# AdaLN feed-forward with routed LoRA on one NeuronCore: the last two tiles in another order, tile 31 in two bands of 324 columns, and ScalarE as a second issuer of stores

## The chip, the cores and the metric

The kernel runs on one core of one Trainium2 chip. The metric is the device time of one execution in microseconds (us). The program is written by hand, engine by engine, with semaphores: no scheduler orders it.

## The reference

`x` holds 128 samples of 32 channels by 512 values, 4096 rows in all. A small network turns each sample's condition vector into softmax weights over eight experts, which mix eight 32x32 channel matrices (and eight biases) into one matrix per sample. The result goes through a base linear layer and through eight LoRA experts that a sparsemax router weights, and is added to `x`:

```
agg_w = einsum('bk,koi->boi', att, weight);  agg_b = att @ bias_k
u = einsum('boi,bih->boh', agg_w, x) + agg_b[:, :, None]
base_out = einsum('bsd,od->bso', u, W_base) + b_base
weights = sparsemax(einsum('bsd,ed->bse', u, W_router) + b_router)
h = einsum('bsd,edr->bser', u, lora_A)
return x + base_out + einsum('bser,bse,ero->bso', h, weights, lora_B)
```

Everything is float32. The products with `W_base`, `lora_A`, `W_router` and `lora_B` are made of three matmuls in the type fp32r: high by high, high by low, low by high part.

## The kernel before

The 4096 rows are 32 tiles of 128 rows. SBUF holds all of them (`xs`), with a matrix per tile (`mixm`) that mixes the channels of its four samples. A prologue computes these matrices; then TensorE (PE) goes through the tiles, and the other engines follow it.

For a tile t, in the order of the data:

- **mix** (L483 to L490): PE transposes and mixes in one, `xs` against `mixm`, into a PSUM bank `ps_y` of its parity. ScalarE (ACT) rounds it to `y_hi` (`hi_y`, L242), VectorE (DVE) subtracts for `y_lo` (`lo_y`, L360).
- **project** (L492 to L501): 24 matmuls of 324 columns. A weight row has 648 columns: two halves of 256 base columns, 64 LoRA columns and 4 router columns (HALF = 324, BH = 256). Each half goes to a PSUM bank of the tile's output pair `ps_out(t)`. Four chunks of the contraction, three products and two halves make 24.
- **route** (L375 to L400, DVE): nine small instructions that turn the router's columns into sparsemax weights and multiply the LoRA columns by them, giving `g`. It starts when the tile's projection is complete (`proj_mm`).
- **transpose_g** (L503, PE) turns `g` into PSUM, ACT rounds it to `gT_hi` (`hi_gT`, L256), DVE subtracts for `gT_lo` (`lo_gT`, L370).
- **lora_out** (L514, PE): six matmuls of 256 columns (L510) add the LoRA output to the base columns. `finish` (L402, DVE) adds the sum to `xs`, and SyncE (SP) stores the tile (`store`, L164).
- Beside that the residual gets the two bias terms: ACT makes `ab_row(t)` (`scale_csum`, L250) and GpSimd (POOL) makes two additions of 128x512 (`residual`, L200; L207 and L210). `finish` waits for them.

PE interleaves tiles by hand (L529 to L547): twelve matmuls of project(t), transpose_g(t-1), eight more, lora_out(t-1), the last four, then mix(t+2). On ACT a round of the loop (L298 to L308) has hi_y(t+2), hi_gT(t), then scale_csum(t+1), and scale_csum(t+1) stands behind hi_gT(t), which waits for PE's transposition.

The end differs, because nothing follows tile 31. PE first makes its 136 LoRA and router columns (12 matmuls, L552), then its 512 base columns in 24 matmuls of 256 columns (`base`, L556 to L561), and puts between these transpose_g(30), lora_out(30) and transpose_g(31). The LoRA of tile 31 comes last, in two halves:

```python
            transpose_g(LAST, ps_gT_last, start=True)
            base(14, 6 * C)
            pe.wait_ge(gT_lo_done, TILES)
            for h in range(2):
                lora_half(LAST, h).then_inc(half_mm, 1)
```

DVE adds each half (L434), and SP stores it (L188). All DMAs of the kernel are issued by SP.

## Time and profile before

| | |
|---|---|
| median of 3 runs | 186.52 us (186.14 to 186.87) |
| the profiled execution: its own time | 186.46 us |
| the profiled execution: span of the trace | 184.6 us |
| TensorE matmul busy (PE) | 180.1 us, 98% of the span |
| TensorE weight load busy (PEld) | 176.0 us, 95% |
| VectorE (DVE), GpSimd (POOL), ScalarE (ACT) busy | 107.8, 95.1 and 60.0 us |
| DMA | 19.42 MB, 105 GB/s on average |

The span runs from the first instruction to the last event in the trace; the execution's own time has 1.86 us around it. Records of PE overlap, since a matmul is issued while the one before drains, so the pace of PE is read from the distance between starts. "PEld" is the loading of the stationary operand. "SPq" is SP issuing a DMA.

### The profile page before, as it was taken

To read this page: it belongs to the slowest core of one execution; us is meant where nothing else is said; L and a number is where in the kernel's file an instruction comes from. 1 tells how busy PE (TensorE), PEld (TensorE's weight loads), DVE (VectorE), ACT (ScalarE), POOL (GpSimd) and SP (SyncE) were. 2 spreads that over 40 slices of the span, in tenths; PEclk is the share of its full clock that TensorE was granted. 3 is DMA by queue.
4 is the path that set the end of the run, shared out by engine and by line. 5 is a ranking of instruction groups with operands and counts; after the bars stand their busy time and mean duration, and the time that the engine had idled before them with its cause. 6 is when DMAs were issued, how large, how long until landed. Compare 5 with 4: busy or idle time off the path is not lost.

```text
span 184.6 us, 3417 instructions
## 1 busy us (share of the span) xinstructions
PE 180.1 (98%) x1288; PEld 176.0 (95%) x1288; DVE 107.8 (58%) x386; ACT 60.0 (32%) x125; POOL 95.1 (52%) x81
## 2 busy tenths in 40 slices
PE   7999999999999999999999999999999999999993
PEld 6688999999999999999999999999999999999992
DVE  2587877765645546656454466554545665545473
ACT  3855455431331333213313332133233322322320
POOL 8595944445554434455544444555444455554453
PEclk9999999999999999999999999999999999999999
DMA  6989999311110111111001111110011111100113
GB/s 173 378 302 399 388 387 387 111 57 57 57 44 16 57 59 60 57 59 60 36 21 57 60 57 57 57 60 30 27 60 59 57 57 60 57 24 33 60 57 114
DMA packets 10543, 19.42 MB, mean 105 GB/s; under 512 B 1176, under 2 KB 1688, under 8 KB 10528
## 3 DMA queue, kind: packets, MB, share of 16 engines
q1 hardware_dynamic: 10528, 19.21, 28.3%
...
q14 instruction: 5, 0.04, 0.1%
...
## 4 chain that ended last, share of the span: by engine, by line
PE 96%; POOL 1%; POOLq 1%; ACT 0%; issue 0%; DVE 0%; DVEq 0%
PE ps_o L499 58%; PE ps_y L484 15%; PE ps_o L510 11%; PE ps_o L446 3%; PE ps_o L505 2%; PE ps_o L440 1%; PE ps_o L472 1%; POOLq L45 1%; POOL xs L207 1%; PE ps_y L552 1%; PE ps_o L525 1%; PE ps_o L480 1%; PE ps_o L560 1%; PE ps_y L454 0%; PE ps_y L457 0%; ACT ab_row L253 0%
## 5 line engine op out<-in xcount | busy, mean ns | idle before, releaser
L207 POOL TENSOR_TENSOR xs<-xs,ab_row 128x512 f32<-128x512 f32 x32 | 41.2, 1288 | 77.4 <-ACT ab_row L253 77.4
L499 PE MATMUL ps_o<-proj_hi,y_hi 128*128 128x324 f32 x240 | 60.3, 333 | 0.0
L499 PE MATMUL ps_o<-proj_lo,y_hi 128*128 128x324 f32 x240 | 55.3, 312 | 0.0
L499 PE MATMUL ps_o<-proj_hi,y_lo 128*128 128x324 f32 x240 | 55.1, 310 | 0.0
L210 POOL TENSOR_TENSOR xs<-xs,b_base 128x512 f32<-128x512 f32 x32 | 41.0, 1282 | 4.6
L405 DVE TENSOR_TENSOR xs<-ps_o,xs 128x512 f32<-128x512 f32 x31 | 21.4, 691 | 36.9 <-PE ps_o L510 36.9
L244 ACT CAST y_hi<-ps_y 128x512 fp32r<-128x512 f32 x31 | 18.2, 586 | 70.2 <-PE ps_y L484 70.2
L499 PEld LDWEIGHTS ps_o<-proj_hi,y_lo 128*128 128x128 f32 x240 | 40.6, 188 | 0.0
L499 PEld LDWEIGHTS ps_o<-proj_lo,y_hi 128*128 128x128 f32 x240 | 39.4, 188 | 0.0
L499 PEld LDWEIGHTS ps_o<-proj_hi,y_hi 128*128 128x128 f32 x240 | 38.2, 189 | 0.2
L484 PE MATMUL ps_y<-mixm,xs 128*128 128x128 f32 x248 | 32.7, 275 | 0.0
L484 PEld LDWEIGHTS ps_y<-mixm,xs 128*128 128x128 f32 x248 | 31.2, 191 | 0.6 <-issue 0.5
L253 ACT ACTIVATE ab_row<-csum,abias 128x512 f32<-128x512 f32 x32 | 23.2, 726 | 0.1
L372 DVE TENSOR_TENSOR gT_lo<-ps_o,gT_hi 128x128 fp32r<-128x128 f32 x31 | 9.0, 292 | 24.4 <-ACT gT_hi L258 24.4
L258 ACT CAST gT_hi<-ps_o 128x128 fp32r<-128x128 f32 x31 | 8.2, 265 | 42.9 <-PE ps_o L505 42.9
L362 DVE TENSOR_TENSOR y_lo<-ps_y,y_hi 128x512 fp32r<-128x512 f32 x31 | 21.2, 684 | 0.4 <-ACT y_hi L244 0.4
L510 PE MATMUL ps_o<-lb_hi,gT_hi 128*128 128x256 f32 x64 | 18.0, 282 | 0.0
L510 PE MATMUL ps_o<-lb_lo,gT_hi 128*128 128x256 f32 x64 | 18.0, 281 | 0.0
L510 PE MATMUL ps_o<-lb_hi,gT_lo 128*128 128x256 f32 x64 | 18.0, 281 | 0.0
L510 PEld LDWEIGHTS ps_o<-lb_hi,gT_lo 128*128 128x128 f32 x64 | 12.2, 191 | 0.0
L510 PEld LDWEIGHTS ps_o<-lb_hi,gT_hi 128*128 128x128 f32 x64 | 12.0, 188 | 0.2 <-DVE gT_lo L372 0.2
L510 PEld LDWEIGHTS ps_o<-lb_lo,gT_hi 128*128 128x128 f32 x64 | 12.0, 188 | 0.0
...
## 6 DMA issues: line engine op xcount, KB each, us to landing
...
```

Of the source, the lines that this page charges most:

```text
L207: nc.gpsimd.tensor_tensor(xs[:, t, :], xs[:, t, :], ab_row[:, t % 2, :], ALU.add).then_inc(x_ab_done, 1)
L210: nc.gpsimd.tensor_tensor(xs[:, t, :], xs[:, t, :], b_base[:, :], ALU.add).then_inc(x_sum_done, 1)
L244: nc.scalar.copy(y_hi[:, t % 2, :, :], ps_y(t % 2)).then_inc(y_hi_done, 1)
L253: nc.scalar.activation(ab_row[:, t % 2, :].rearrange("p (h n) -> p h n", h=2), csum[:, :, 0:BH], ACT.Copy, scale=abias[:, t, :]).then_inc( ...
L258: nc.scalar.copy(gT_hi[:, t % 2, :], ps).then_inc(gT_hi_done, 1)
L362: nc.vector.tensor_tensor(y_lo[:, t % 2, :, :], ps_y(t % 2), y_hi[:, t % 2, :, :].bitcast(F32), ALU.subtract).then_inc(y_lo_done, 1)
L372: nc.vector.tensor_tensor(gT_lo[:, t % 2, :], ps, gT_hi[:, t % 2, :].bitcast(F32), ALU.subtract).then_inc(gT_lo_done, 1)
L405: nc.vector.tensor_tensor(xs[:, t, :].rearrange("p (h n) -> p h n", h=2), ps_out(t)[:, :, 0:BH], xs[:, t, :].rearrange("p (h n) -> p h n", ...
L446: mm = nc.tensor.matmul(ps_out(0)[:, h, 0:HALF], proj_raw[:, c, 2 * HALF:], proj_raw[:, c, h * HALF:(h + 1) * HALF], start=(c == 0), stop= ...
L484: return nc.tensor.matmul(ps[:, c, :], xs[:, t, c * P:(c + 1) * P], mixm[:, t, :], start=True, stop=True)
L499: mm = nc.tensor.matmul(ps_out(t)[:, h, 0:HALF], a[:, t % 2, c, :], b[:, c, h, :], start=(m < 2), stop=(m >= 6 * C - 2), skip_group_check= ...
L510: mm = nc.tensor.matmul(ps_out(t)[:, h, 0:BH], a[:, t % 2, :], b[:, h * BH:(h + 1) * BH], start=False, stop=(n == 2), skip_group_check=True)
```

## The change

- **Column order of the weights.** The first half stays base, LoRA, router; the second becomes LoRA, router, base. So the 136 small columns lie together in the middle of the 648. In PSUM the first half of a tile now begins at column 68, so that the base columns are 68 to 323 of both banks and the small columns follow on from one bank to the next. `g`'s transposition and route's scratch change banks. `csum` is laid out accordingly.
- **Tile 31 in two bands.** Instead of 12 matmuls of 136 columns and 24 of 256 it has 24 of 324: a middle band (the 136 small columns and 94 base columns on either side) in 12, and an outer band (162 base columns at either end) in 12.
- **Order of the end on PE.** After twelve matmuls of project(30) and transpose_g(29) come the middle band of tile 31, lora_out(29), eight of project(30), transpose_g(31), the last four of project(30), two of the outer band, the LoRA of the middle (three matmuls of 2x94 columns), eight of the outer band, transpose_g(30), the last two, the LoRA of the outer band (three of 324), and last the LoRA of tile 30 in two halves.
- **DVE** routes tile 31 before it finishes tile 29, and tile 30 after that; it then adds the middle, the outer band and the two halves of tile 30.
- **ACT** makes scale_csum(t+1) ahead of hi_gT(t) in every round, and the last ab_row ahead of both last hi_gT.
- **Stores.** The last two tiles go out in five pieces: SP issues the middle of tile 31 and the first half of tile 30; ACT issues two pieces of the outer band and the second half of tile 30. `xs` has a tile more and `lb_hi`, `lb_lo` are twice as wide, for the access patterns alone.

```diff
+    SMALL = HALF - BH
+    QUARTER = HALF // 2
+    SIDE = QUARTER - SMALL
...
+        def ps_half(t, h):
+            return ps_out(t)[:, h, SMALL * (1 - h):SMALL * (1 - h) + HALF]
+
+        def ps_base(t):
+            return ps_out(t)[:, :, SMALL:HALF]
+
+        def ps_small(t):
+            b = 2 * out_buffer(t) * 512 + HALF
+            return ps_o_flat[:, b:b + 2 * (512 - HALF)].rearrange("p (h n) -> p h n", h=2)[:, :, 0:SMALL]
+
         def ps_gT(t):
-            return ps_out(t)[:, 0, HALF:HALF + P]
+            return ps_out(t)[:, 1, HALF:HALF + P]
...
+        ps_mid_last, ps_outer_last = ps_out(LAST)[:, 0, 0:HALF], ps_out(LAST)[:, 1, 0:HALF]
+        ps_small_last = ps_mid_last[:, SIDE:SIDE + 2 * SMALL].rearrange("p (h n) -> p h n", h=2)
+        ps_mid_base = ps_out(LAST)[:, 0, 0:2 * (HALF - SIDE)].rearrange("p (h n) -> p h n", h=2)[:, :, 0:SIDE]
+        ps_outer_base = ps_outer_last.rearrange("p (h n) -> p h n", h=2)
         ps_gT_last = ps_y_all[:, LAST % 2, 256:256 + P]
-        ps_base_last = ps_out(LAST)
+        ps_scratch_last = ps_out(LAST)[:, 0, :]
+
+        def mid(row):
+
+            return row[:, QUARTER:QUARTER + 2 * SIDE].rearrange("p (h n) -> p h n", h=2)
+
+        def outer(row):
+
+            return row[:, 0:2 * (D - QUARTER)].rearrange("p (h n) -> p h n", h=2)[:, :, 0:QUARTER]
...
-            for t in range(LAST):
+            for t in range(LAST - 1):
                 store(t)
-            for h in range(2):
-                sp.wait_ge(half_done, h + 1)
-                half = slice(h * BH, (h + 1) * BH)
-                sp.dma_start(out_t[LAST][:, half], xs[:, LAST, half]).then_inc(stored, 16)
-            sp.wait_ge(stored, 16 * (TILES + 1))
+            xs_last = xs[:, LAST:TILES + 1, :].rearrange("p t d -> p (t d)")
+            sp.wait_ge(mid_done, 1)
+            sp.dma_start(mid(out_t[LAST]), mid(xs_last)).then_inc(stored, 16)
+            sp.wait_ge(half_done, 1)
+            sp.dma_start(out_t[LAST - 1][:, 0:BH], xs[:, LAST - 1, 0:BH]).then_inc(stored, 16)
+            sp.wait_ge(stored, 16 * (TILES + 3))
...
-            for t in range(TILES):
-                if t > 0 and t + 2 < TILES:
+            for t in range(LAST - 1):
+                if t > 0:
                     hi_y(t + 2)
-                if t < LAST:
-                    hi_gT(t, ps_gT(t))
-                if t + 1 < TILES:
-                    scale_csum(t + 1)
+                scale_csum(t + 1)
+                hi_gT(t, ps_gT(t), t + 1)
...
-            hi_gT(LAST, ps_gT_last)
+            scale_csum(LAST)
+            hi_gT(LAST, ps_gT_last, LAST)
+            hi_gT(LAST - 1, ps_gT(LAST - 1), TILES)
+
+            row = out_t[LAST].rearrange("p (h n) -> p h n", h=2)
+            xs_last = xs[:, LAST:TILES + 1, :].rearrange("p t d -> p (t d)")
+            act.wait_ge(outer_done, 1)
+            act.dma_start(row[:, 0, 0:QUARTER], outer(xs_last)[:, 0]).then_inc(stored, 16)
+            act.dma_start(row[:, 1, BH - QUARTER:BH], outer(xs_last)[:, 1]).then_inc(stored, 16)
+            act.wait_ge(half_done, 2)
+            act.dma_start(out_t[LAST - 1][:, BH:D], xs[:, LAST - 1, BH:D]).then_inc(stored, 16)
...
+                if t == LAST - 2:
+                    route(LAST, ps_small_last, route_scratch(ps_scratch_last, HALF), LAST)
                 finish(t)
-            route(LAST - 1, ps_out(LAST - 1)[:, :, BH:HALF], route_scratch(ps_out(LAST - 1)[:, 1, :], HALF))
-            route(LAST, ps_small_last, route_scratch(ps_y_all[:, LAST % 2, :], 384),
-                  in_gap=lambda: lo_gT(LAST - 1, ps_gT(LAST - 1)))
-            lo_gT(LAST, ps_gT_last)
-            finish(LAST - 1)
+            lo_gT(LAST, ps_gT_last, LAST)
+            route(LAST - 1, ps_small(LAST - 1), route_scratch(ps_out(LAST - 1)[:, 0, :], HALF + SMALL), TILES)
+            xs_last = xs[:, LAST:TILES + 1, :].rearrange("p t d -> p (t d)")
             dve.wait_ge(x_sum_done, TILES)
+            dve.wait_ge(mid_mm, 1)
+            nc.vector.tensor_tensor(mid(xs_last), ps_mid_base, mid(xs_last), ALU.add).then_inc(mid_done, 1)
+            lo_gT(LAST - 1, ps_gT(LAST - 1), TILES)
+            dve.wait_ge(outer_mm, 1)
+            nc.vector.tensor_tensor(outer(xs_last), ps_outer_base, outer(xs_last), ALU.add).then_inc(outer_done, 1)
             for h in range(2):
                 dve.wait_ge(half_mm, h + 1)
-                xh = xs[:, LAST, h * BH:(h + 1) * BH]
-                nc.vector.tensor_tensor(xh, ps_base_last[:, h, 0:BH], xh, ALU.add).then_inc(half_done, 1)
+                xh = xs[:, LAST - 1, h * BH:(h + 1) * BH]
+                nc.vector.tensor_tensor(xh, ps_base(LAST - 1)[:, h], xh, ALU.add).then_inc(half_done, 1)
...
+            pe.wait_ge(y_lo_done, LAST - 1)
+            pe.wait_ge(out_done, last_in_buffer(LAST - 1) + 1)
+            project(LAST - 1, 0, 3 * C)
+            transpose_g(LAST - 2, ps_gT(LAST - 2), LAST - 1)
+
+            def project_last(cols, ps, first, last):
+                for m in range(first, last):
+                    c, (a, b) = m // 3, ((y_hi, proj_hi), (y_hi, proj_lo), (y_lo, proj_hi))[m % 3]
+                    quarters = b[:, c, :, :].rearrange("p h n -> p (h n)").rearrange("p (q n) -> p q n", q=4)
+                    mm = nc.tensor.matmul(ps, a[:, LAST % 2, c, :], quarters[:, cols, :], start=(m == 0),
+                                          stop=(m == 3 * C - 1), skip_group_check=True)
+                return mm
+
+            def lora_last(ps, cols):
+                for n, (a, b) in enumerate(((gT_hi, lb_hi), (gT_hi, lb_lo), (gT_lo, lb_hi))):
+                    mm = nc.tensor.matmul(ps, a[:, LAST % 2, :], cols(b), start=False, stop=(n == 2), skip_group_check=True)
+                return mm
+
+            MID, OUTER = slice(1, 3), slice(0, 4, 3)
             pe.wait_ge(y_lo_done, LAST)
-            for m in range(3 * C):
-                c, (a, b) = m // 3, ((y_hi, proj_hi), (y_hi, proj_lo), (y_lo, proj_hi))[m % 3]
-                mm = nc.tensor.matmul(ps_small_last, a[:, LAST % 2, c, :], b[:, c, :, BH:HALF],
-                                      start=(m == 0), stop=(m == 3 * C - 1))
-            mm.then_inc(proj_mm, 1)
-
-            def base(first, last):
-                for m in range(first, last):
-                    c, n, h = m // 6, m % 6 // 2, m % 2
-                    a, b = ((y_hi, proj_hi), (y_hi, proj_lo), (y_lo, proj_hi))[n]
-                    nc.tensor.matmul(ps_base_last[:, h, 0:BH], a[:, LAST % 2, c, :], b[:, c, h, 0:BH],
-                                     start=(m < 2), stop=(m >= 6 * C - 2), skip_group_check=True)
-
             pe.wait_ge(out_done, last_in_buffer(LAST) + 1)
-            base(0, 8)
-            transpose_g(LAST - 1, ps_gT(LAST - 1))
-            base(8, 14)
-            lora_out(LAST - 1)
-            transpose_g(LAST, ps_gT_last, start=True)
-            base(14, 6 * C)
+            project_last(MID, ps_mid_last, 0, 3 * C).then_inc(proj_mm, 1)
+            lora_out(LAST - 2)
+            project(LAST - 1, 3 * C, LORA_AT)
+            transpose_g(LAST, ps_gT_last, LAST, start=True)
+            project(LAST - 1, LORA_AT, 6 * C).then_inc(proj_mm, 1)
+            project_last(OUTER, ps_outer_last, 0, 2)
+            pe.wait_ge(gT_lo_done, LAST)
+            lora_last(ps_mid_base, mid).then_inc(mid_mm, 1)
+            project_last(OUTER, ps_outer_last, 2, 10)
+            transpose_g(LAST - 1, ps_gT(LAST - 1), TILES)
+            project_last(OUTER, ps_outer_last, 10, 3 * C)
+            lora_last(ps_outer_base, outer).then_inc(outer_mm, 1)
             pe.wait_ge(gT_lo_done, TILES)
             for h in range(2):
-                lora_half(LAST, h).then_inc(half_mm, 1)
+                lora_half(LAST - 1, h).then_inc(half_mm, 1)
...
-    proj = np.concatenate([wbT, la, wrT], axis=2).reshape(D, -1)
+    halves = [np.concatenate([wbT[:, 0], la[:, 0], wrT[:, 0]], axis=1), np.concatenate([la[:, 1], wrT[:, 1], wbT[:, 1]], axis=1)]
+    proj = np.concatenate(halves, axis=1)
```

On PE, at the very end of the program (L560, L552 and L604 are projection matmuls, L505 and L552 with `const_sb,g` a transposition, L510, L557 and L610 LoRA), before:

```order
L505 MATMUL ps_y<-const_sb,g 128x128 [waits g_done]
L560 MATMUL ps_o<-proj_lo,y_hi 128x256 x2
L560 MATMUL ps_o<-proj_hi,y_lo 128x256 x2
L560 MATMUL ps_o<-proj_hi,y_hi 128x256 x2
L560 MATMUL ps_o<-proj_lo,y_hi 128x256 x2
L560 MATMUL ps_o<-proj_hi,y_lo 128x256 x2
L510 MATMUL ps_o<-lb_hi,gT_hi 128x256 [waits gT_lo_done]
```

and the same place of the change:

```order
L552 MATMUL ps_o<-const_sb,g 128x128 [waits g_done]
L604 MATMUL ps_o<-proj_lo,y_hi 128x324
L604 MATMUL ps_o<-proj_hi,y_lo 128x324
L610 MATMUL ps_o<-lb_hi,gT_hi 128x324
L610 MATMUL ps_o<-lb_lo,gT_hi 128x324
L610 MATMUL ps_o<-lb_hi,gT_lo 128x324
L557 MATMUL ps_o<-lb_hi,gT_hi 128x256 [waits gT_lo_done]
```

Between the last transposition and the LoRA that needs it there stood ten matmuls of 256 columns; now there are five of 324, and the tile is 30 instead of 31.

On PE, about 1.9 us of matmuls earlier, the change has the first two handovers of tile 31:

```order
L552 MATMUL ps_y<-const_sb,g 128x128 [waits g_done]
L546 MATMUL ps_o<-proj_lo,y_hi 128x324 x2
L546 MATMUL ps_o<-proj_hi,y_lo 128x324 x2
L604 MATMUL ps_o<-proj_hi,y_hi 128x324
L604 MATMUL ps_o<-proj_lo,y_hi 128x324
L610 MATMUL ps_o<-lb_hi,gT_hi 128x2x94 [waits gT_lo_done]
```

Six matmuls stand between tile 31's transposition and its first LoRA matmul.

On ACT, the last rows of the program, before:

```order
L244 CAST y_hi<-ps_y 128x512 [waits y_mm]
L258 CAST gT_hi<-ps_o 128x128 [waits gT_mm]
L253 ACTIVATE ab_row<-csum,abias 128x512 [waits x_ab_done]
L258 CAST gT_hi<-ps_o 128x128 [waits gT_mm]
L253 ACTIVATE ab_row<-csum,abias 128x512 [waits x_ab_done]
L258 CAST gT_hi<-ps_y 128x128 [waits gT_mm]
```

and of the change:

```order
L280 CAST y_hi<-ps_y 128x512 [waits y_mm]
L289 ACTIVATE ab_row<-csum,abias 128x512 [waits x_ab_done]
L294 CAST gT_hi<-ps_o 128x128 [waits gT_mm]
L289 ACTIVATE ab_row<-csum,abias 128x512 [waits x_ab_done]
L294 CAST gT_hi<-ps_y 128x128 [waits gT_mm]
L294 CAST gT_hi<-ps_o 128x128 [waits gT_mm]
L350 DMA out_dram<-xs 128x162 [waits outer_done]
L351 DMA out_dram<-xs 128x162
L353 DMA out_dram<-xs 128x256 [waits half_done]
```

The last ab_row stood behind the transposition of tile 30's `g`; now it stands behind that of tile 29's, and three stores end the program.

## Rows read from the trace of the kernel before

**Rows 1.** The page: busy time by engine, share of the span, instructions

```profile
PE 180.1 (98%) x1288; PEld 176.0 (95%) x1288; DVE 107.8 (58%) x386; ACT 60.0 (32%) x125; POOL 95.1 (52%) x81
```

**Rows 2.** Windows: one round at mid-kernel (stretch; busy us and instructions by engine)

```profile
100.00:105.28 5.28, 5.28 (x41) 5.27 (x40) 2.94 (x11) 1.47 (x3) 2.56 (x3) 1.00 0.14 53
```

**Rows 3.** Timeline of PE at the end (start, us, engine, line, tiles, shape, count)

```profile
172.63 0.27 PE L505 MATMUL ps_o<-const_sb,g 128*128 128x128 f32 x1
...
173.93 0.28 PE L510 MATMUL ps_o<-lb_hi,gT_hi 128*128 128x256 f32 x1
...
174.52 0.28 PE L510 MATMUL ps_o<-lb_hi,gT_lo 128*128 128x256 f32 x1
174.64 0.46 PE L499 MATMUL ps_o<-proj_lo,y_hi 128*128 128x324 f32 x2
...
175.23 0.23 PE L552 MATMUL ps_y<-proj_hi,y_hi 128*128 128x136 f32 x1
...
176.52 0.45 PE L560 MATMUL ps_o<-proj_hi,y_hi 128*128 128x256 f32 x2
...
180.10 0.40 PE L560 MATMUL ps_o<-proj_lo,y_hi 128*128 128x256 f32 x2
180.33 0.40 PE L560 MATMUL ps_o<-proj_hi,y_lo 128*128 128x256 f32 x2
180.57 0.28 PE L510 MATMUL ps_o<-lb_hi,gT_hi 128*128 128x256 f32 x1
```

**Rows 4.** Timeline of ACT, DVE and PE: the handover of gT, tiles 29 and 30

```profile
172.93 0.27 ACT L258 CAST gT_hi<-ps_o 128x128 fp32r<-128x128 f32 x1 [1.31 <-PE ps_o L505]
173.23 0.29 DVE L372 TENSOR_TENSOR gT_lo<-ps_o,gT_hi 128x128 fp32r<-128x128 f32 x1 [0.82 <-ACT gT_hi L258]
...
178.12 0.29 DVE L372 TENSOR_TENSOR gT_lo<-ps_o,gT_hi 128x128 fp32r<-128x128 f32 x1 [0.40 <-ACT gT_hi L258]
178.47 0.19 PEld L510 LDWEIGHTS ps_o<-lb_hi,gT_hi 128*128 128x128 f32 x1 [0.18 <-DVE gT_lo L372]
178.69 0.29 PE L510 MATMUL ps_o<-lb_lo,gT_hi 128*128 128x256 f32 x1
```

**Rows 5.** Timeline of DVE: finish of tile 29, the first and last instruction of route(30)

```profile
174.91 0.69 DVE L405 TENSOR_TENSOR xs<-ps_o,xs 128x512 f32<-128x512 f32 x1 [1.39 <-PE ps_o L510]
175.51 0.17 DVE L380 TENSOR_TENSOR ps_o<-ps_o,zb 128x8 f32<-128x8 f32 x1
176.80 0.29 DVE L398 TENSOR_TENSOR g<-hb,ps_o 128x128 f32<-128x128 f32 x1
```

**Rows 6.** Timeline of ACT, POOL and DVE: tile 0's gT_hi, and the residual of tile 31

```profile
19.68 0.27 ACT L258 CAST gT_hi<-ps_o 128x128 fp32r<-128x128 f32 x1 [0.84 <-PE ps_o L505]
...
171.03 0.59 ACT L244 CAST y_hi<-ps_y 128x512 fp32r<-128x512 f32 x1 [2.50 <-PE ps_y L484]
173.09 0.73 ACT L253 ACTIVATE ab_row<-csum,abias 128x512 f32<-128x512 f32 x1
177.99 0.72 ACT L253 ACTIVATE ab_row<-csum,abias 128x512 f32<-128x512 f32 x1
178.85 1.29 POOL L207 TENSOR_TENSOR xs<-xs,ab_row 128x512 f32<-128x512 f32 x1 [2.19 <-ACT ab_row L253]
180.29 1.28 POOL L210 TENSOR_TENSOR xs<-xs,b_base 128x512 f32<-128x512 f32 x1
181.60 0.76 DVE L434 TENSOR_TENSOR xs<-ps_o,xs 128x256 f32<-128x256 f32 x2 [0.83 <-POOL xs L210]
```

**Rows 7.** Timeline of SP (issues), and of L188 the durations and the landing

```profile
182.06 0.81 SPq L188 DMA_DIRECT2D out_dram<-xs  x2
L188 SPq DMA_DIRECT2D out_dram<-xs x2: 332/384/436, 182.1 to 182.4; - x2
DMA to landing us min/median/max: 1.7/1.8/1.8
6.09 0.65 SPq L180 DMA_DIRECT2D b_base<-b_row_dram  x1
```

More of the change, by code:

```diff
@@ L61, in adaln_ffn_program @@
         lb_raw = sb("lb_raw", [P, D])
-        lb_hi = sb("lb_hi", [P, D], F32R)
-        lb_lo = sb("lb_lo", [P, D], F32R)
-        csum = sb("csum", [P, 2, HALF])
+        lb_hi = sb("lb_hi", [P, 2 * D], F32R)
+        lb_lo = sb("lb_lo", [P, 2 * D], F32R)
+        csum_all = sb("csum", [P, 2 * (HALF + SMALL)])
         ones = sb("ones", [P, P])
@@ L152, in adaln_ffn_program @@
         half_mm, half_done = sem("half_mm"), sem("half_done")
+        mid_mm, mid_done, outer_mm, outer_done = (sem(n) for n in ("mid_mm", "mid_done", "outer_mm", "outer_done"))
         x_t = x.rearrange("(t p) d -> t p d", p=P)
@@ L231, in _ @@
                 nc.gpsimd.tensor_tensor(zh, abias[:, :, :].broadcast_to([P, TILES, EH]),
-                                        csum[:, h, BH + HH:HALF].unsqueeze(1).broadcast_to([P, TILES, EH]),
+                                        csum_small[:, h, HH:SMALL].unsqueeze(1).broadcast_to([P, TILES, EH]),
                                         ALU.mult).then_inc(zb_part, 1)
@@ L252, in scale_csum, with hi_gT @@
                     act.wait_ge(x_ab_done, t - 1)
-                nc.scalar.activation(ab_row[:, t % 2, :].rearrange("p (h n) -> p h n", h=2), csum[:, :, 0:BH],
+                nc.scalar.activation(ab_row[:, t % 2, :].rearrange("p (h n) -> p h n", h=2), csum_base,
                                      ACT.Copy, scale=abias[:, t, :]).then_inc(ab_row_done, 1)
-            def hi_gT(t, ps):
-                act.wait_ge(gT_mm, t + 1)
+            def hi_gT(t, ps, count):
+                act.wait_ge(gT_mm, count)
                 nc.scalar.copy(gT_hi[:, t % 2, :], ps).then_inc(gT_hi_done, 1)
@@ L289, in _ @@
             act.wait_ge(csum_small_done, 1)
-            nc.scalar.copy(csum[:, :, 0:BH], ps_csum[:, :, 0:BH]).then_inc(csum_base_done, 1)
+            nc.scalar.copy(csum_base, ps_csum_base).then_inc(csum_base_done, 1)
             act.wait_ge(abias_done, SPT)
@@ L356, in _ @@
             dve.wait_ge(csum_mm, 1)
-            nc.vector.tensor_copy(csum[:, :, BH:HALF], ps_csum[:, :, BH:HALF]).then_inc(csum_small_done, 1)
+            nc.vector.tensor_copy(csum_small, ps_csum_small).then_inc(csum_small_done, 1)
             lo_proj(3)
@@ L404, in finish @@
                 dve.wait_ge(out_mm, t + 1)
[L405 removed]
+                nc.vector.tensor_tensor(xs[:, t, :].rearrange("p (h n) -> p h n", h=2), ps_base(t),
                                         xs[:, t, :].rearrange("p (h n) -> p h n", h=2), ALU.add).then_inc(out_done, 1)
             for t in range(LAST - 1):
[L409 removed]
+                route(t, ps_small(t), route_scratch(ps_out(t)[:, 0, :], HALF + SMALL), t + 1)
                 if t == 0:
                     dve.wait_ge(lb_hi_done, 1)
[L412 removed]
+                    nc.vector.tensor_tensor(lb_lo[:, 0:D], lb_raw[:, :], lb_hi[:, 0:D].bitcast(F32),
                                             ALU.subtract).then_inc(lb_lo_done, 1)
[L414 removed]
+                else:
                     lo_y(t + 2)
[L416 removed]
+                lo_gT(t, ps_gT(t), t + 1)
                 if t == 0:
@@ L498, in project, with transpose_g @@
                         pe.wait_ge(proj_lo_done[c], 1)
-                    mm = nc.tensor.matmul(ps_out(t)[:, h, 0:HALF], a[:, t % 2, c, :], b[:, c, h, :],
+                    mm = nc.tensor.matmul(ps_half(t, h), a[:, t % 2, c, :], b[:, c, h, :],
                                           start=(m < 2), stop=(m >= 6 * C - 2), skip_group_check=True)
                 return mm
-            def transpose_g(t, ps, start=False):
-                pe.wait_ge(g_done, t + 1)
+            def transpose_g(t, ps, count, start=False):
+                pe.wait_ge(g_done, count)
                 nc.tensor.matmul(ps, g[:, t % 2, :], ident, is_transpose=True, start=start, stop=True,
@@ L509, in lora_half @@
                 for n, (a, b) in enumerate(((gT_hi, lb_hi), (gT_hi, lb_lo), (gT_lo, lb_hi))):
-                    mm = nc.tensor.matmul(ps_out(t)[:, h, 0:BH], a[:, t % 2, :], b[:, h * BH:(h + 1) * BH],
+                    mm = nc.tensor.matmul(ps_base(t)[:, h], a[:, t % 2, :], b[:, h * BH:(h + 1) * BH],
                                           start=False, stop=(n == 2), skip_group_check=True)
@@ L524, in _ @@
             for h in range(2):
-                mm = nc.tensor.matmul(ps_out(0)[:, h, 0:HALF], mixm[:, 0, :], v0[:, h, :], start=True, stop=True,
+                mm = nc.tensor.matmul(ps_half(0, h), mixm[:, 0, :], v0[:, h, :], start=True, stop=True,
                                       skip_group_check=True)
@@ L528, in _ @@
             mix(2)
-            for t in range(1, LAST):
+            for t in range(1, LAST - 1):
                 pe.wait_ge(y_lo_done, t)
```

42 lines of the change are left out of this document (19 added, 23 removed).

## The prediction

> **What bounds the kernel.** I read the busy times first: TensorE (PE) is busy 98% of the span, loading weights 95%, and no other engine is above 58% [rows 1]. Then one round at mid-kernel: in 5.28 us PE is busy 5.28, and VectorE (DVE) 2.94, ScalarE (ACT) 1.47, GpSimd (POOL) 2.56 [rows 2]. So per round only PE's work counts, and that work is not changed. What is left is the end: PE's timeline from the last regular transposition to the last matmul [rows 3], the handovers between PE, ACT and DVE [rows 4, 5], the residual [rows 6] and the last stores [rows 7].
>
> Two things hold the end back. First, tile 31's small columns: twelve matmuls of 136 columns take 175.23 to 176.52, 0.108 us each, where 136 of the 256-column pace would be about half that; four of 256 take 180.10 to 180.57 (0.118 each), four of 324 take 174.64 to 175.23 (0.148 each) [rows 3]. Second, POOL: the last ab_row runs at 177.99, behind gT_hi of tile 30, so POOL ends at 181.57, and the first half-addition starts at 181.60 because of POOL [rows 6]. PE's last six matmuls end their slots at 180.57 + 0.71 = 181.28 (six take 173.93 to 174.64), and DVE follows the end of a slot by 0.27 (174.64 to 174.91) [rows 3, 5]. So without POOL the second half-addition could have started at 181.55. It did at 181.94 (181.60 + 0.76 - 0.42, a half taking 0.42) [rows 6].
>
> **The rounds before the end: zero.** Same matmuls, same count. ACT's ab_row (0.73) moves ahead of gT_hi. ACT idled 1.31 there [rows 4], so 0.58 is left. In tile 0 the gap is 0.84, which leaves 0.11 [rows 6]. If that cover were gone, each 0.1 us that gT_hi came late would still be partly hidden: gT_lo of tile 29 starts at 173.23, its operand may load 0.35 later (178.12 to 178.47), at 173.58, and PE wants it for the matmul at 173.93 [rows 3, 4]. The wait that ab_row carries is on a POOL addition of an earlier round. The shifted PSUM columns, the swapped banks and the wider csum change no shape; no row shows a price for an offset, so I bound it by 0 on either side and leave the doubt to the rivals.
>
> **PE's work at the end.** Tile 31 before: 1.29 + 24 x 0.118 = 4.12 us. Now 24 x 0.148 = 3.55. Gain 0.57. LoRA before, for tiles 30 and 31: 12 x 0.118. Now three matmuls of 188 columns (between 0.108 and 0.118, I take 0.11), three of 324 and six of 256: 0.33 + 0.44 + 0.71, against 1.42: a loss of 0.06. A transposition costs 0.11 (172.63 to 173.93 is one and eight matmuls) and their number stays. The wait for gT_lo of tile 30 (178.47 where the matmuls before it allowed 178.34, and 0.10 more until the pace is regained, 178.47 to 178.69) goes: about 0.23 [rows 3, 4]. From 172.63, PE's work is 36 x 0.148 + 3 x 0.11 + 0.71 + 0.33 + 0.44 + 0.71 = 7.85, so PE would end at **180.48** if it never waited.
>
> The Trainium skill speaks against this gain: "TensorE: Matmul & The Clock Gate", section Back-to-back issue gap, gives an isolated matmul N/2.4 + 2.5 ns, and by it (an estimate of that page) tile 31 would take 3.33 us before and 3.30 now. This trace disagrees for 136 columns, with 108 ns where that formula has 59; the page's weight load, 107 ns for 128 columns, agrees with it.
>
> **The four handovers that take their place.** Three durations. (a) Route: a slot's end to DVE's first instruction 0.27, first to last 1.29 (175.51 to 176.80), last to PE's load 0.35 [rows 3 to 5]: 1.91. (b) A transposition to the LoRA load: 0.30 to ACT, 0.30 to DVE, 0.35 to PE [rows 3, 4]: 0.95. (c) A late operand is in the matmul stream 0.10 after its load [rows 4]. The new sequence:
> - Middle band 172.74 to 174.52, lora_out(29) to 175.23, eight matmuls to 176.41. Route(31) is ready at 174.52 + 1.91 + 0.10 = 176.53. **Wait 0.12.** Transposition, four matmuls (tile 30's projection complete at 177.23), two outer ones: 177.53.
> - gT_lo(31): 176.53 + 0.95 + 0.10 = 177.58. **Wait 0.05.** DVE fits finish(29), 0.69, between route(31) and this: 176.3 to 176.9, needed at 177.1. Middle LoRA to 177.91, eight outer to 179.09.
> - Route(30): 177.23 + 1.91 + 0.10 = 179.24. **Wait 0.15.** Transposition, two outer, outer LoRA: 180.09.
> - gT_lo(30): 179.24 + 1.05 = 180.29. **Wait 0.20.** Six LoRA matmuls: **181.00**, 0.28 before the old 181.28.
>
> **DVE and POOL.** The last ab_row now follows gT_hi of tile 29 (173.09), not tile 30's, and POOL makes both residuals in four additions of 1.3 to 1.4 from about 172.4, done by 178. First needed at 179.1: covered. So the POOL wait goes, and the work late next is PE's. Middle addition 179.1 (in the gap before gT_lo(30)). Outer: 180.09 + 0.27 = 180.36, with 324 columns between 0.42 (256) and 0.69 (512), about 0.49: to 180.85. Halves: the first at 180.65 + 0.27 = 180.92, the second at 181.00 + 0.27 = 181.27, where it was 181.94. **Gain 0.67.**
>
> **Stores.** Three issues go to ACT, and no row shows an issue of ACT. The nearest are SP's at the same place, 0.33 to 0.44, and the longest elsewhere is 0.65 [rows 7]; from below I bound it by nothing. I take SP's mean, 0.38, since it is the same size at the same time. ACT issues the outer pair from 180.89 to 181.65, and its last store is ready at 181.27 + 0.42 + 0.04 = 181.73. That fits by 0.08, so ACT's issue costs nothing up to 0.42 each. Landing stays 1.8 us. Had SP kept all five, the last would have gone out at 180.89 + 3 x 0.38 = 182.03, 0.30 later. SP is past store(29) by then. The page "DMA: Bandwidth & Descriptors" of the Trainium skill, section SWDGE vs HWDGE vs iDMA, puts DMAs issued from ScalarE on the same hardware path as SyncE's; no run here shows that.
>
> **Sum.** 186.46 (the profiled execution) - 0.67 = 185.79. The median of the runs is 0.06 above that execution: **185.9 us**, 0.34% less. About 0.5%, 0.93 us, is what a measurement of this kernel can tell from no change, so the likeliest verdict is no change, with the time a little lower.
>
> **Rivals.**
> 1. *The handovers cost less.* With no wait at all PE ends at 180.48. DVE then paces the tail (outer from 180.04, the halves at 180.45 and 180.79): 1.15 gained, 185.4. For it: each wait is a difference of a few hundredths. Against: each is worked out from rows that repeat all through the trace. Over 0.93 from half the waits gone. Chance 0.18.
> 2. *They cost more*, or something small slips in DVE, which now has all of it in series: 0.3 to 0.5 later, 186.2 to 186.4. Chance 0.13.
> 3. *Equal columns, equal time*: a stream that goes by columns alone gives tile 31 nothing and leaves the 0.57 in: 186.4. The twelve at 0.108 speak against it. It is the isolated formula named above. Chance 0.02.
> 4. *Slower: ACT's issues.* The outer pair stands ahead of the last store on ACT. With x us per issue the last store goes out 2x - 0.84 later from x = 0.42; at 0.65 that is 0.46 (186.3), from 0.76 the gain is gone, and at 1.3 (twice the longest row) 1.76: 187.6. For it: the margin is only 0.08. Against: every SP issue of this size is under 0.45. Chance 0.06, a third of it past 0.5%.
> 5. *A price per round*: shifted columns or gT_hi later. 0.05 us a round is 1.5 us: 187.4. It takes 2 ns on each projection matmul. Nothing in the rows speaks for it. Chance 0.04.
> 6. *The outer band reads its operand in two runs.* Priced as two matmuls of at least 0.108, fifteen of them add 1.0, of which the waits absorb 0.35: 186.5. At two full slots each: 187.7. Against: the 136 columns were two runs of 68 and ran at the common pace. Chance 0.04.
> 7. *The change doesn't free the residual*, if the last ab_row waited on POOL after all: the halves at 181.6 again, 186.5. Chance 0.03.
>
> **How the numbers follow.** The forecast, 185.6 to 186.2, has 0.50. Faster by over 0.5%: 0.20 (rival 1 and a piece of the forecast's edge). Slower by over 0.5%: 0.07 (of rivals 4, 5 and 6). The same: 0.73. The range reaches down to rival 1, 185.3, and up over rivals 2, 3 and 7 to 186.6.
>
> **What would show it.** Right: rounds of 5.28 us; the last matmul slot ending near 181.0, with four small waits of PE, the one before the last LoRA the largest; tile 31's residual done by 178; the last addition starting near 181.3; ACT's three issues under 0.45 each. Wrong: a round above 5.30; outer matmuls more than 0.15 apart; DVE still waiting for POOL; ACT issuing the outer pair past 181.7.

## The result, and the profile after

The changed kernel takes 185.7 us (185.31 to 186.04, 7 runs) against 186.52 (7 runs). The ratio on record is 0.9949, 95% interval 0.9932 to 0.9966: 0.95 us less, with 0.63 and 1.27 as the ends of the interval. It is not the quotient of the two medians, which lie 0.82 us apart (0.9956). Forecast were 185.9 and 0.6 us less. The time came out a little lower than forecast, and a good part of the gain comes from a place that the forecast had at zero.

The page of the kernel after, its span, busy times, and part 3 (DMA queues: packets, MB, share of 16 engines' span):

```profile
span 184.0 us, 3395 instructions
PE 178.8 (97%) x1276; PEld 174.4 (95%) x1276; DVE 108.7 (59%) x387; ACT 60.1 (33%) x125; POOL 95.6 (52%) x81
q1 hardware_dynamic: 10384, 18.91, 28.1%
q10 hardware_dynamic: 432, 0.30, 0.5%
```

PE has 12 matmuls less (1276 against 1288 [rows 1]), and there is a second queue, q10, with 0.30 MB: ScalarE's three stores. The profiled execution took 185.83 us, 0.63 less than that of before.

PE's timeline of the kernel after, from the last regular transposition to the last matmul:

```profile
172.58 0.27 PE L552 MATMUL ps_o<-const_sb,g 128*128 128x128 f32 x1
172.61 0.40 PE L604 MATMUL ps_o<-proj_hi,y_hi 128*128 128x324 f32 x1
...
174.51 0.28 PE L557 MATMUL ps_o<-lb_hi,gT_hi 128*128 128x256 f32 x1
...
176.41 0.27 PE L552 MATMUL ps_y<-const_sb,g 128*128 128x128 f32 x1
...
177.27 0.31 PE L604 MATMUL ps_o<-proj_lo,y_hi 128*128 128x324 f32 x1
177.41 0.31 PE L610 MATMUL ps_o<-lb_hi,gT_hi 128*128 128x188 f32 x1
177.56 0.27 PE L610 MATMUL ps_o<-lb_lo,gT_hi 128*128 128x188 f32 x1
...
179.01 0.28 PE L552 MATMUL ps_o<-const_sb,g 128*128 128x128 f32 x1
...
179.72 0.32 PE L610 MATMUL ps_o<-lb_hi,gT_lo 128*128 128x324 f32 x1
179.97 0.39 PE L557 MATMUL ps_o<-lb_hi,gT_hi 128*128 128x256 f32 x1
180.19 0.28 PE L557 MATMUL ps_o<-lb_lo,gT_hi 128*128 128x256 f32 x1
...
180.66 0.28 PE L557 MATMUL ps_o<-lb_hi,gT_lo 128*128 128x256 f32 x1
```

The middle band's twelve take 172.61 to 174.51. The last slot ends at 180.66 + 0.12 = 180.78, 8.20 us after the transposition at 172.58. Before it was 181.28 - 172.63 = 8.65 [rows 3]. Four weight loads of the same trace (PEld) are those of the four handovers:

```profile
176.35 0.14 PEld L552 LDWEIGHTS ps_y<-const_sb,g 128*128 128x128 f32 x1
...
177.37 0.19 PEld L610 LDWEIGHTS ps_o<-lb_hi,gT_hi 128*128 128x128 f32 x1
...
178.96 0.14 PEld L552 LDWEIGHTS ps_o<-const_sb,g 128*128 128x128 f32 x1
...
179.97 0.19 PEld L557 LDWEIGHTS ps_o<-lb_hi,gT_hi 128*128 128x128 f32 x1 [0.20 <-DVE gT_lo L416]
```

Undelayed, a load starts one matmul slot (0.148) ahead of its own matmul. So the first three are late by 0.09, 0.10 and 0.10. Yet both transpositions start on time (176.41 and 179.01), and the first LoRA matmul of the middle is followed after 0.15 rather than 0.11. Only the fourth costs something to speak of: from 179.87, where the slot before it ends, to 180.07 in effect, 0.20.

VectorE's, GpSimd's and ScalarE's timelines of the kernel after:

```profile
174.71 0.17 DVE L424 TENSOR_TENSOR ps_o<-ps_o,zb 128x8 f32<-128x8 f32 x1 [1.23 <-PE ps_o L604]
...
178.82 0.35 DVE L474 TENSOR_TENSOR xs<-ps_o,xs 128x188 f32<-128x188 f32 x1
...
180.07 0.49 DVE L477 TENSOR_TENSOR xs<-ps_o,xs 128x324 f32<-128x324 f32 x1 [0.16 <-PE ps_o L610]
180.62 0.78 DVE L481 TENSOR_TENSOR xs<-ps_o,xs 128x256 f32<-128x256 f32 x2
```

```profile
176.45 1.29 POOL L246 TENSOR_TENSOR xs<-xs,b_base 128x512 f32<-128x512 f32 x1
```

```profile
180.60 0.37 ACTq L350 DMA_DIRECT2D out_dram<-xs  x1
181.01 0.45 ACTq L351 DMA_DIRECT2D out_dram<-xs  x1
181.50 0.45 ACTq L353 DMA_DIRECT2D out_dram<-xs  x1
```

GpSimd ends tile 31 at 177.74, and the wait of 0.83 for it is gone [rows 6]. The pair of halves starts at 180.62 instead of 181.60, and the last store is issued at 181.50 instead of 182.44. And then the landing, the time from a store's issue to its completion, gives some back, as the DMA view of the last microseconds of the kernel after shows (issues: count, KB, median us to landing):

```profile
out_dram<-xs ACTq DMA_DIRECT2D x2, 81.0 KB, 1.9
out_dram<-xs SPq DMA_DIRECT2D x1, 128.0 KB, 2.1
out_dram<-xs ACTq DMA_DIRECT2D x1, 128.0 KB, 2.1
```

2.1 us, where the halves landed in 1.7 to 1.8 before [rows 7]. Issued 0.94 sooner, the kernel ends only 0.6 sooner. From 179 us on both kernels store the same bytes, but the pieces of tile 31 make more packets of them; the two lines are of before and of after:

```profile
DMA packets 432, 0.52 MB, mean 89 GB/s; under 512 B 48, under 2 KB 304, under 8 KB 432
```

```profile
DMA packets 720, 0.52 MB, mean 89 GB/s; under 512 B 80, under 2 KB 720, under 8 KB 720
```

### The profile page after: what moved, and what is told of

It is laid out like the page before. It is cut to its first block, busy times and chain, and to the rows that moved or that the text cites. A ratio compares the mean times of both kernels' runs of the same rounds, so it can differ in the third digit from the quotient of the medians.

```text
span 184.0 us, 3395 instructions
## 1 busy us (share of the span) xinstructions
PE 178.8 (97%) x1276; PEld 174.4 (95%) x1276; DVE 108.7 (59%) x387; ACT 60.1 (33%) x125; POOL 95.6 (52%) x81
## 4 chain that ended last, share of the span: by engine, by line
PE 96%; ACT 1%; DVE 1%; issue 0%; POOL 0%; POOLq 0%
PE ps_o L546 58%; PE ps_y L531 15%; PE ps_o L557 12%; PE ps_o L604 2%; PE ps_o L552 2%; PE ps_o L493 1%; PE ps_o L487 1%; PE ps_o L519 1%; ACT L312 1%; PE ps_o L572 1%; PE ps_o L527 1%; PE ps_o L610 0%; DVE xs L481 0%; PE ps_y L501 0%; PE ps_y L504 0%; DVE att L377 0%
## 5 line engine op out<-in xcount | busy, mean ns | idle before, releaser
L447 DVE TENSOR_TENSOR xs<-ps_o,xs 128x512 f32<-128x512 f32 x30 | 20.7, 692 | 35.2 <-PE ps_o L557 35.1
L557 PE MATMUL ps_o<-lb_hi,gT_hi 128*128 128x256 f32 x62 | 17.4, 281 | 0.0
L557 PE MATMUL ps_o<-lb_lo,gT_hi 128*128 128x256 f32 x62 | 17.3, 279 | 0.0
L557 PE MATMUL ps_o<-lb_hi,gT_lo 128*128 128x256 f32 x62 | 17.2, 278 | 0.0
L557 PEld LDWEIGHTS ps_o<-lb_hi,gT_hi 128*128 128x128 f32 x62 | 11.6, 188 | 0.2 <-DVE gT_lo L416 0.2
L557 PEld LDWEIGHTS ps_o<-lb_lo,gT_hi 128*128 128x128 f32 x62 | 11.7, 188 | 0.0
L557 PEld LDWEIGHTS ps_o<-lb_hi,gT_lo 128*128 128x128 f32 x62 | 11.6, 188 | 0.0
```

The lines of the kernel that those rows point to most:

```text
L447: nc.vector.tensor_tensor(xs[:, t, :].rearrange("p (h n) -> p h n", h=2), ps_base(t), xs[:, t, :].rearrange("p (h n) -> p h n", h=2), ALU. ...
L557: mm = nc.tensor.matmul(ps_base(t)[:, h], a[:, t % 2, :], b[:, h * BH:(h + 1) * BH], start=False, stop=(n == 2), skip_group_check=True)
```

## The experiments

Runs differ by some tenths in their prologue, so positions are given from T, the start of the last regular transposition, transpose_g(29) (172.63 before). "Rounds" is T less the start of project(1), "landing" that of the last store. The span's end is known to 0.05. Each row's positions are of one trace.

| run | ratio to before (95%) | rounds | last issue - T | landing | end - T |
|---|---|---|---|---|---|
| before | 1 | 155.18 | 9.81 | 1.8 | 12.0 |
| changed | 0.9949 (0.9932 to 0.9966) | 154.80 | 8.92 | 2.1 | 11.4 |
| changed again | 0.9954 (0.9939 to 0.9969) | 154.80 | 8.92 | 2.3 | 11.6 |
| e1 residual only | 0.9972 (0.9958 to 0.9986) | 155.14 | 9.40 | 1.8 | 11.65 |
| e2 old ACT rounds | 0.9950 (0.9933 to 0.9966) | 154.87 | 8.91 | 2.2 | 11.5 |
| e3 all on SP | 0.9986 (0.9972 to 1.0001) | 154.80 | 9.33 | 1.8 | 11.9 |
| e4 split middle | 0.9997 (0.9983 to 1.0012) | 154.80 | 9.79 | 2.0 | 12.2 |
| e5 no outer stores | 0.9928 (0.9910 to 0.9946) | 154.79 | 8.91 | 1.8 | 11.1 |
| e6 outer shared | 0.9933 (0.9915 to 0.9952) | 154.83 | 8.85 | 2.3 | 11.6 |
| e7 lora29 later | 0.9932 (0.9918 to 0.9945) | 154.80 | 8.95 | 2.1 | 11.45 |
| e8 both | 0.9956 (0.9941 to 0.9972) | 154.82 | 8.71 | 2.3 | 11.4 |
| e9 outer in one DMA | 0.9944 (0.9929 to 0.9959) | 154.83 | 8.85 | 2.0 | 11.3 |
| e10 four on SP | 0.9937 (0.9921 to 0.9952) | 154.80 | 8.95 | 1.9 | 11.4 |
| e12 outer first | 0.9972 (0.9951 to 0.9992) | 154.83 | 8.69 | 2.7 | 11.7 |

**e1, the residual alone.** In the kernel before, ScalarE's order only:

```diff
-                if t < LAST:
-                    hi_gT(t, ps_gT(t))
                 if t + 1 < TILES:
                     scale_csum(t + 1)
+                if t < LAST:
+                    hi_gT(t, ps_gT(t))
```

> The kernel before with one part of the change alone: in every round and at the end ScalarE makes ab_row(t+1) ahead of gT_hi(t). Theory (the residual of tile 31 is what held back the last two additions by 0.39 us, and the rounds have room for the move): the first of the last two additions starts near 181.2 instead of 181.6, the second near 181.55, GpSimd ends tile 31 before 178, rounds stay 5.28 us, time 186.1 us, 0.4 under the kernel before. Rival (TensorE's end was just behind GpSimd's, so nothing is won): 186.4 to 186.5. Rival (gT_hi comes late in each round): a round above 5.30 us and a time above 187.

The wait of the last additions in e1:

```profile
181.62 0.76 DVE L434 TENSOR_TENSOR xs<-ps_o,xs 128x256 f32<-128x256 f32 x2 [0.42 <-PE ps_o L510]
```

With T at 173.05 the pair starts at T + 8.57 instead of T + 8.97 (181.60 - 172.63): 0.40, and now behind PE, not GpSimd. The last store is issued 0.41 sooner and still lands in 1.8. The ratio's interval (0.26 to 0.78 us less) holds the 0.4 expected. The rounds are as before, 155.14.

**e2, the old order in the rounds.** In the changed kernel, `scale_csum(t + 1)` goes back behind `hi_gT(t, ...)` in the loop; the last one stays ahead.

> The changed kernel with ScalarE's old order in the rounds (gT_hi(t), then ab_row(t+1)); only the very last ab_row stays ahead of the last two gT_hi. Theory (the rounds have slack and only the last ab_row's place counts): GpSimd ends tile 31 at about 179.4 instead of 177.7, the middle addition waits for it by about half a microsecond in a gap of VectorE, gT_lo of tile 30 comes 0.05 later, time within 0.1 of the changed kernel. Rival (the move in the rounds is a gain of its own): 0.3 or more above the changed kernel.

In e2's timeline of VectorE the middle addition waits for GpSimd and nothing else moves:

```profile
179.37 0.35 DVE L474 TENSOR_TENSOR xs<-ps_o,xs 128x188 f32<-128x188 f32 x1 [0.45 <-POOL xs L246]
```

The same time, and 0.07 of difference in the rounds. Of the move on ScalarE only the last ab_row counts.

**e4, the cost of narrow matmuls.**

```diff
-            project_last(MID, ps_mid_last, 0, 3 * C).then_inc(proj_mm, 1)
+            for m in range(3 * C):
...
+                nc.tensor.matmul(ps_mid_base, a[:, LAST % 2, c, :], side, start=(m == 0), stop=(m == 3 * C - 1), skip_group_check=True)
+                mm = nc.tensor.matmul(ps_mid_last[:, SIDE:SIDE + 2 * SMALL], a[:, LAST % 2, c, :],
+                                      row[:, QUARTER + SIDE:QUARTER + SIDE + 2 * SMALL], start=False,
+                                      stop=(m == 3 * C - 1), skip_group_check=True)
```

> The changed kernel with the middle band's twelve matmuls of 324 columns cut into twelve of 188 and twelve of 136, the same columns. Theory (a matmul of few columns takes about 0.11 us, whatever its columns): the band takes 12 x (0.11 + 0.108) = 2.6 us instead of 1.8, everything behind it shifts, time 0.8 above the changed kernel: 186.5. Rival (the stream goes by columns): no change, 185.7.

PE's timeline of e4, first and last of the band, and the LoRA behind it:

```profile
172.41 0.33 PE L620 MATMUL ps_o<-proj_hi,y_hi 128*128 128x188 f32 x1
...
174.90 0.30 PE L620 MATMUL ps_o<-proj_hi,y_lo 128*128 128x188 f32 x1
175.03 0.25 PE L621 MATMUL ps_o<-proj_hi,y_lo 128*128 128x136 f32 x1
175.12 0.33 PE L557 MATMUL ps_o<-lb_hi,gT_hi 128*128 128x256 f32 x1
```

From the band's first matmul to the LoRA behind it, 2.71 us for the same columns that took 174.51 - 172.61 = 1.90: 0.81 more. The last issue comes 0.87 later and the time is 0.0048 or 0.9 us above the changed kernel's. The whole cost of twelve matmuls more shows, so the time does not go by columns.

**e3, all five stores on SyncE.** The three `act.dma_start` move to SP, in the order middle, outer, outer, first half, second half.

> The changed kernel with all five last stores issued by SyncE in the order middle, outer, outer, first half, second half. Theory (the time follows the issue of the last store): the last store is issued at about 181.8 instead of 181.5 and lands 2.1 us later, time 186.0 us, 0.3 above the changed kernel. Rival (the last stores share the DMA engines, and it is their bytes that end the kernel): the last store is issued later but lands in 1.8 to 1.9 us, time within 0.1 of the changed kernel's 185.7.

SP's issues in e3, and its landing (that of the last store):

```profile
180.56 0.33 SPq L225 DMA_DIRECT2D out_dram<-xs  x1
180.94 0.43 SPq L226 DMA_DIRECT2D out_dram<-xs  x1
181.41 0.43 SPq L228 DMA_DIRECT2D out_dram<-xs  x1
181.89 0.43 SPq L230 DMA_DIRECT2D out_dram<-xs  x1
DMA to landing us min/median/max: 1.8/1.8/1.8
```

Neither theory came out whole: the landing is the rival's, the time is above both. The last store goes out 0.41 later and lands at T + 9.33 + 1.8 = T + 11.1; in the changed kernel it was 8.92 + 2.1 = 11.0, and 8.92 + 2.3 = 11.2 when it ran again. So the moment of landing did not move. But the kernel took 0.6 us longer (0.9986 against 0.9952, the mean of the two), and its trace has 0.4 of it on SP behind the last wait: among the instructions of SP at the end of e3 (duration in ns, start in us)

```profile
L48 SPq COMPARE_BRANCH  x1: 33/33/33, 183.7 to 183.7; - x1
L48 SPq DRAIN  x1: 70/70/70, 184.2 to 184.2; - x1
```

where the changed kernel has

```profile
L48 SPq COMPARE_BRANCH  x1: 33/33/33, 183.7 to 183.7; - x1
L48 SPq DRAIN  x1: 7/7/7, 183.8 to 183.8; - x1
L48 SPq EVENT_SEMAPHORE  x1: 17/17/17, 184.0 to 184.0; - x1
```

**e10, four on SyncE**, with the outer band as one DMA:

```diff
+            edges = bass.AP(row.tensor, row.offset, [row.ap[0], [D - QUARTER, 2], [1, QUARTER]])
+            sp.wait_ge(outer_done, 1)
+            sp.dma_start(edges, outer(xs_last)).then_inc(stored, 16)
```

> All last stores on SyncE, with the outer band in one DMA (four instead of the five of the run with all on SyncE). That run landed its last store at the same time after the last regular transposition as the changed kernel (11.14 us against 11.12), but SyncE then took about 0.4 us longer from its last wait to its end. Theory (ScalarE's issues gain nothing in landing, and the 0.4 us is SyncE's own, at the end of a program that is two DMAs longer): with one DMA less it may be gone, last store lands 11.1 us after the transposition, time within 0.1 of the changed kernel if it is gone, 0.4 above if it stays. Rival (issuing from one queue costs 0.3 us of landing after all): lands at 11.4 or later.

The last issue is at T + 8.95 and lands at T + 10.85, sooner than the changed kernel's 11.0 and 11.2, and the ratio is 0.9937, within the noise of the changed kernel's. The pause between branch (183.2) and drain is gone, but a shorter one stands behind the drain, in e10

```profile
L48 SPq DRAIN  x1: 7/7/7, 183.3 to 183.3; - x1
L48 SPq EVENT_SEMAPHORE  x1: 17/17/17, 183.7 to 183.7; - x1
```

0.4 us where the changed kernel has 0.2. So e10 ends at T + 11.4, level with the changed kernel, though it landed sooner. The rival, a landing at 11.4 or later, fell. No run shows a gain of ScalarE as a second issuer over one DMA less on SyncE. What makes SP pause, in e3 and in e10, is open; more DMAs in its program went with it both times.

**e9, one outer DMA on ScalarE.** The same `edges` in ScalarE's program.

> The changed kernel with the outer band stored by one DMA of 128x2x162 elements from ScalarE instead of two of 128x162. Theory (the stores in flight end the kernel, not their issue): ScalarE is free 0.4 us sooner, the last store goes out at once, 0.06 us sooner, and lands at the same time as in the changed kernel, time within 0.1 of it. Rival (the issue counts): 0.1 or more below it.

The last issue comes 0.07 sooner and lands in 2.0, and the ratio, 0.9944, is within the noise of the changed kernel's. The theory stands, but a gain of 0.1, the rival's, could not be told from it.

**e5, two stores left out.** The two `act.dma_start` of the outer band are removed.

> The changed kernel without the two stores of tile 31's outer band (columns 0 to 161 and 350 to 511 of the last 128 rows are not written); everything else stays. Theory one (the landing of the last store, 2.1 us in the changed kernel against 1.8 before, is long because four stores are in flight together): the last store lands in 1.8 us and is issued 0.06 sooner, time 185.3 to 185.4. Theory two (ScalarE's queue or its store is slower by itself): it still lands in 2.1 us, time 185.65.

Theory one: the last issue is where it was (T + 8.91), so ScalarE's two issues ahead of it cost nothing; it lands in 1.8, and the end comes 0.36 sooner (11.06 against 11.42). With the two stores went bytes, packets and two issues at once, so it does not tell which of them counts.

**e6, a piece of the outer band on each queue.** ScalarE's `L351` moves to SP, ahead of the first half.

> The changed kernel with one piece of the outer band stored by ScalarE and the other by SyncE. Theory (the time follows the issue of the last store): ScalarE is free when the second half is ready, the last issue comes at 181.44 instead of 181.50, time 0.05 less. Rival (bytes in flight end the kernel): the pieces start 0.4 us earlier and so drain earlier, the last store lands in 1.9 us, time 0.1 to 0.2 less. If SyncE's second piece still holds back the first half: 0.1 more.

The last issue comes 0.07 sooner, the landing takes 2.3 (2.5 for the first half): the trace shows no gain, and the ratio is not apart from the changed kernel's. The rival's 1.9 did not come.

**e7, lora_out(29) later.** On PE:

```diff
-            lora_out(LAST - 2)
-            project(LAST - 1, 3 * C, LORA_AT)
+            project(LAST - 1, 3 * C, 6 * C).then_inc(proj_mm, 1)
             transpose_g(LAST, ps_gT_last, LAST, start=True)
-            project(LAST - 1, LORA_AT, 6 * C).then_inc(proj_mm, 1)
-            project_last(OUTER, ps_outer_last, 0, 2)
-            pe.wait_ge(gT_lo_done, LAST)
-            lora_last(ps_mid_base, mid).then_inc(mid_mm, 1)
-            project_last(OUTER, ps_outer_last, 2, 10)
+            lora_out(LAST - 2)
+            project_last(OUTER, ps_outer_last, 0, 8)
             transpose_g(LAST - 1, ps_gT(LAST - 1), TILES)
-            project_last(OUTER, ps_outer_last, 10, 3 * C)
+            project_last(OUTER, ps_outer_last, 8, 3 * C)
+            pe.wait_ge(gT_lo_done, LAST)
+            lora_last(ps_mid_base, mid).then_inc(mid_mm, 1)
```

> The changed kernel with TensorE's end in another order: project(30) is completed right behind the middle band, then transpose_g(31), lora_out(29), eight outer matmuls, transpose_g(30), the last four, the LoRA of the middle, of the outer band, and of tile 30; VectorE routes tile 30 right behind tile 31, and gT_hi and gT_lo have three buffers. Theory (the 0.20 us that the last LoRA still waits for gT_lo goes, and the end follows it): TensorE's last slot ends 0.2 sooner, the last addition starts 0.2 sooner, time 185.5. Rival (the additions on VectorE or the stores are next in line): TensorE ends 0.2 sooner but the time is 0.1 less at most.

PE's last matmul, VectorE's and ScalarE's last rows in e7, whose T is 172.55:

```profile
180.46 0.28 PE L557 MATMUL ps_o<-lb_hi,gT_lo 128*128 128x256 f32 x1
...
180.06 0.49 DVE L477 TENSOR_TENSOR xs<-ps_o,xs 128x324 f32<-128x324 f32 x1
180.48 0.74 DVE L481 TENSOR_TENSOR xs<-ps_o,xs 128x256 f32<-128x256 f32 x2
...
181.50 0.46 ACTq L353 DMA_DIRECT2D out_dram<-xs  x1
```

PE ends its last slot at T + 8.03 instead of 8.20: the wait before the last LoRA is gone. But the additions follow one another without a gap now and start only 0.11 sooner, the outer one no sooner than before, so ScalarE's third issue comes at T + 8.95. The rival, by the trace. The ratio, 0.9932, is the lowest of a complete kernel, but its interval meets the changed kernel's, and the trace shows no 0.3 us.

**e8, e6 and e7 together.**

> The two changes of the runs before together. Theory: their gains add, 185.4 us, 0.994 of the kernel before. Rival (the stores' bytes are the bound at the end): the same as the better of the two.

The last issue is 0.21 sooner, the landing 2.3, the end where it was: what the issue gains, the landing gives back. The gains did not add; the ratio, 0.9956, is that of the changed kernel.

**e12, the outer band first**: e7 with `lora_last(ps_outer_base, outer)` ahead of that of the middle, on VectorE too.

> The run with lora_out(29) later, and in addition the LoRA of the outer band ahead of that of the middle on TensorE, and the outer addition ahead of the middle one on VectorE; the stores follow. Theory (the last stores drain together and the one thing that counts is how early their bytes start): the outer pieces go out 0.35 us sooner, ScalarE is free when the last half is ready, the last store goes out 0.15 to 0.2 us sooner and lands 0.2 sooner, time 0.2 below the changed kernel, about 0.9940 of the kernel before. Rival (nothing is left to win behind TensorE's end): the same as the run with lora_out(29) later.

A miss. The last issue came 0.23 sooner, as expected, and then took 2.7 us to land (view of L353 in e12):

```profile
DMA to landing us min/median/max: 2.7/2.7/2.7
```

It ends at T + 11.7, against 11.4 and 11.6 of the changed kernel. Its ratio, 0.9972, is above 0.9949 and 0.9954, but the intervals overlap, so that it is slower is not shown; that it is not the 0.2 faster expected is. "How early the bytes start" is not the rule either.

**The changed kernel again.**

> The changed kernel once more, beside the next three on the same chip: 0.995 of the kernel before, 185.6 to 185.8 us.

0.9954, as expected. The same program lands its last store in 2.3 here and 2.1 in the first trace, so 0.2 us of landing between two traces need not be an effect of an edit.

## Why the prediction was right, and what it missed

**The rounds, forecast at zero: a gain of 0.38.** This is the step that failed. One round is 0.013 us (0.38 / 29.3) shorter. The starts of project(1) in the traces of before, e1, after, and changed again, in that order:

```profile
17.45 0.55 PE L499 MATMUL ps_o<-proj_hi,y_hi 128*128 128x324 f32 x2
```

```profile
17.91 0.55 PE L499 MATMUL ps_o<-proj_hi,y_hi 128*128 128x324 f32 x2
```

```profile
17.78 0.55 PE L546 MATMUL ps_o<-proj_hi,y_hi 128*128 128x324 f32 x2
```

```profile
17.58 0.54 PE L546 MATMUL ps_o<-proj_hi,y_hi 128*128 128x324 f32 x2
```

From there to T (172.63, 173.05, 172.58, 172.38) it is 155.18 and 155.14 with the old layout and 154.80 and 154.80 with the new, over 29 rounds and a third: 0.38 in all. The other ten kernels with the new layout have 154.79 to 154.87. e2 excludes ScalarE's order as the cause, and e1 does so from the other side. What is left is what the change moves in memory: the PSUM columns that begin at 68, the banks of gT and of route's scratch, csum's order, and the places in SBUF of all that lies behind `xs`, which has a tile more. Averaged over 27 rounds of the traces of before and after, start to start, the eight matmuls of mix(t+2) account for 0.001 of the difference and the matmuls that write the output banks for the rest. I had bounded the price of an offset by 0 because no row showed one, and put the doubt into rival 5 as a loss only. Which of these it is wasn't tried, so the cause stays open within them.

**Tile 31 in 24 matmuls, 0.57 forecast: about 0.5 came.** The middle band has 1.82 us (172.69, where the transposition's slot of 0.11 ends, to 174.51) and the outer band as much, 3.64 against 4.12; the matmuls go out every 0.15 rather than 0.148. The mechanism is shown by e4 from the other side (0.81 in the band for twelve matmuls more, 0.83 expected). Rival 3, equal columns in equal time, fell with it. So did the isolated formula of the Trainium skill's page "TensorE: Matmul & The Clock Gate" (Back-to-back issue gap) as a price for this stream: by it, an estimate, e4's split would add 12 x 2.5 ns, 0.03 us, to the band. Rival 6 fell too: the outer matmuls, with their operand in two runs, go out every 0.15, no slower than the middle ones, whose operand is in one.

**The handovers, 0.52 of waiting forecast: about 0.25 came.** The last, 0.20 forecast, was 0.20. The two waits of the transpositions (0.12 and 0.15) came to nothing: their loads were late by 0.09 and 0.10, and the matmuls started on time. The rule (c), taken from a LoRA load that was 0.24 late, does not hold for 0.1 ahead of a transposition. The small one before the LoRA of the middle (0.05) is there: its three matmuls take 177.41 to 177.79, 0.38 instead of 0.33. PE ended at T + 8.20, forecast T + 8.37, and 7.85 of that was work: of the 0.35 beyond it, 0.20 and 0.05 are these waits and 0.1 is the pace of the two bands. So rival 1, the handovers cost less, was half right.

**VectorE and the residual, 0.67 forecast: about 0.9.** GpSimd's wait went, as e1 shows by itself with 0.40, and rival 7 fell with it. Counted to the start of the second half's addition and to the last issue (T + 9.81 against T + 8.92), it is 0.9. Beside PE's 0.17, an addition that waits for PE alone started 0.20 behind the slot's end (174.51 to 174.71, 179.87 to 180.07, 180.42 to 180.62), not 0.27. The 0.27 is found where an instruction waits for two semaphores: finish [rows 5], in all 29 that wait for PE in the trace of before, and e1's first half (181.35 to 181.62). That the second semaphore is the cause was not tried.

**ScalarE's issues, 0.38 each forecast: 0.37, 0.45 and 0.45.** Free of charge, as e5 shows. Rival 4 fell. But they brought nothing that one DMA less on SyncE doesn't (e10).

**Landing, 1.8 forecast: 2.1 to 2.3.** The second miss, 0.3 us against the change. e5 takes two stores out and has 1.8 again, so the company in which the last store travels matters. It is not that alone: e3 has all five in as many packets as the changed kernel (720), and 1.8 too, with one queue and the last issue 0.41 later. Bytes, packets, queues and spacing were not taken apart. Of the 0.9 us that the last store is issued sooner (T + 8.92 against T + 9.81), 0.55 is left at the end in the first trace, and 0.35 when the changed kernel ran again.

**The sum.** From T the profiled execution ends 0.55 sooner, the rounds are 0.38 shorter: 0.93, where the runs have 0.95 by the ratio and 0.82 by the medians; the second trace gives 0.35 + 0.38 = 0.73. Its own time is only 0.63 less because its prologue came 0.33 later than in the one trace of before (17.78 against 17.45); e1, with the prologue of before, had 17.91. So the forecast of 0.67 for the tail was near 0.55 by two errors that partly cancel, additions that came 0.2 sooner than forecast and a landing 0.3 later, which is luck. The rounds' 0.38 was in no term, and only the width of the range covered it. The likeliest verdict, no change by the 0.5% bound, stands on the edge: 0.51% less, and the bound lies within the interval.
